# Last group's expert products from resident weights chosen by a register on TensorE, in a fused decoder layer

## The diff under test

Quads of the last group no longer load weights: TensorE reads the four expert numbers into registers and takes the weights from the 16 resident ones, now one tile `wres`, of which the attention's tiles are views. Their rows go to four buffers, made of the two weight buffers. The order of the jobs on each engine, the placement in PSUM and the number of empty last steps are new; the waits of a VectorE or GpSimd job on the one before it go by one semaphore of each engine. The diff, cut:

```diff
+        last_rows = [w[:].rearrange("p (i k) c l o -> p i (k c l o)", i=2)[:, i].rearrange("p (a n) -> p a n", a=4) for w in wblk for i in range(2)]
...
-        qst = [sb(f"qst{i}", [128, NT, NHA, 64], f16) for i in range(2)]
+        wres = sb("wres", [128, NE, CH, 2, C], f16)
+        home = [wres[:, k:k + 2].rearrange("p k c l o -> p (k c l o)") for k in range(0, NE, 2)]
+        qst = [x.rearrange("p (t h s) -> p t h s", t=NT, h=NHA) for x in home[2:4]]
...
+            def load_last(q):
+                g, use = NG - 1, use_of(NG - 1, q)
+                sp.wait_ge(sc_done[g], 16 * 2 * NT * GROUPS[g])
+                sp.wait_ge(f_quad, use_of(g, 0) if q < 4 else use - 3)
+                sp.dma_start_transpose(last_rows[q % 4], ubuf[g % 2][512 * q:512 * q + 512, :]).then_inc(last_in[q % 4], 16)
+
             def load_quad(g, q):
+                if g == NG - 1:
+                    return load_last(q)
...
+            def quad_last(q):
+                g, use = NG - 1, use_of(NG - 1, q)
+                pe.wait_ge(d_tab, g + 1)
+                experts = [pe.eng.value_load(tab_i[0:1, g, 4 * q + k:4 * q + k + 1], min_val=0, max_val=NE - 1) for k in range(4)]
+                psum_free(pe, use, "m")
+                pe.wait_ge(w_res, 16 * NE // 2)
+                pe.wait_ge(last_in[q % 4], 16 * (q // 4 + 1))
+                x = last_rows[q % 4]
+                for k, e in enumerate(experts):
+                    rows, w = bass.ts(k, 128), [[wres[:, bass.ds(e, 1), c, l].rearrange("p e o -> p (e o)") for l in range(2)] for c in range(CH)]
+                    pieces = []
+                    for c in range(CH):
+                        pieces += [(x[:, c, rows], w[c][0]), (x[:, c, rows], w[c][1]), (x[:, CH + c, rows], w[c][0])]
+                    last = split_product(ring_of(use, "m")[:, bass.ts(k, C)], pieces)
+                last.then_inc(f_quad, 1)
+
             def quad(g, q):
+                if g == NG - 1:
+                    return quad_last(q)
```

More of the change, by code:

```diff
@@ L215, in decoder_layer @@
         wx = nc.dram_tensor("wx", (NE, 128, CH * 2 * C), f16, kind="Internal").ap()
[L216 to L220, removed]
+        wx_v = [wres[:, k:k + 2] for k in range(0, NE, 2)]
         ubuf = [nc.dram_tensor(f"ubuf{i}", (MOST * 128, 2 * C), f16, kind="Internal").ap() for i in range(2)]
@@ L548, in body @@
+                expert_store(i, 1)
+                if quad_at(i, 0, False): load_quad(*quad_at(i, 0, False))
+                if join_at(i - 5, 1, False) is not None: reload(join_at(i - 5, 1, False))
                 if join_at(i - 1, 0, False) is not None: reload(join_at(i - 1, 0, False))
+                if quad_at(i - 1, 2, True): load_quad(*quad_at(i - 1, 2, True))
+                expert_load(i, 2)
+                clear_rows(i, 0)
                 if quad_at(i - 1, 1, False): store_quad(*quad_at(i - 1, 1, False))
-                if join_at(i - 2, 0, False) is not None: store_out(join_at(i - 2, 0, False))
@@ L571, in body @@
-                if quad_at(i, 1, True): load_quad(*quad_at(i, 1, True))
-                if l2 and l2.n == B - 1: resident()
-                if quad_at(i, 2, True): load_quad(*quad_at(i, 2, True))
+                if early(by_dma(l2, "qm")): qm_turn(l2, 1)
+                if late(by_dma(l2, "qm")): qm_turn(l2, 1)
+                if late(by_dma(l1, "k")): k_turn(l1, 1)
+                expert_store(i, 2)
+                if join_at(i - 1, 1, False) is not None: store_out(join_at(i - 1, 1, False))
@@ new lines, in body @@
+                if quad_at(i - 1, 1, True): store_quad(*quad_at(i - 1, 1, True))
+                if early(by_dma(l1, "q")): q_turn(l1, 1)
+                if late(by_dma(l1, "q")): q_turn(l1, 1)
+                if join_at(i - 1, 0, True) is not None: store_out(join_at(i - 1, 0, True))
+                if quad_at(i, 0, True): load_quad(*quad_at(i, 0, True))
+                if early(l6) and l6.n < DENSE: keep(l6)
+                if quad_at(i, 1, False): load_quad(*quad_at(i, 1, False))
+                expert_load(i, 3)
@@ L574, in body @@
+                if early(by_dma(l1, "k")): k_turn(l1, 1)
+                if late(by_dma(l1, "qm")): qm_turn(l1, 0)
+                if quad_at(i - 1, 2, True): store_quad(*quad_at(i - 1, 2, True))
+                expert_store(i, 3)
                 if join_at(i - 1, 1, True) is not None: store_out(join_at(i - 1, 1, True))
                 if early(by_dma(l1, "qm")): qm_turn(l1, 0)
+                if join_at(i, 0, True) is not None: reload(join_at(i, 0, True))
+                if quad_at(i, 1, True): load_quad(*quad_at(i, 1, True))
@@ L576, in body @@
+                if quad_at(i - 3, 2, False): load_quad(*quad_at(i - 3, 2, False))
+                if late(by_dma(l0, "k")): k_turn(l0, 0)
                 clear_rows(i, 1)
-                if late(by_dma(l0, "k")): k_turn(l0, 0)
-                if late(l6) and l6.n < DENSE: keep(l6)
-                if join_at(i - 5, 1, False) is not None: store_out(join_at(i - 5, 1, False))
-                if late(by_dma(l0, "q")): q_turn(l0, 0)
-                if quad_at(i - 1, 2, True): store_quad(*quad_at(i - 1, 2, True))
+                if join_at(i, 1, True) is not None: reload(join_at(i, 1, True))
@@ L582, in body @@
+                if join_at(i - 1, 0, False) is not None: store_out(join_at(i - 1, 0, False))
+                if l2 and l2.n == B - 1: resident()
                 if quad_at(i, 0, True): store_quad(*quad_at(i, 0, True))
-                if early(by_dma(l0, "k")): k_turn(l0, 0)
+                if late(l5) and l5.n < DENSE: keep(l5)
                 if l7 and l7.n >= DENSE: send(l7)
-                if join_at(i - 3, 1, False) is not None: reload(join_at(i - 3, 1, False))
             for i in range(STEPS):
@@ L598, in _, with link @@
             chain = {}
-            def link(ins, s, seq, per, key):
-                chain[key] = chain.get(key, 0) % per + 1
-                ins.then_inc(s, 1)
-                pool.wait_ge(s, seq.n * per + chain[key])
+            def link(ins):
+                chain["n"] = chain.get("n", 0) + 1
+                ins.then_inc(pool_link, 1)
+                pool.wait_ge(pool_link, chain["n"])
             g.memset(gbias[:], 0.0)
@@ L676, in p_rstd_step @@
                 rstd(p_rs[:], p_ve[:], p_mv, NT, 1e-5, p_var, b.n + 1,
-                     lambda i: link(i, pool_p, b, 3, "p"), p_rstd, p_off[:])
+                     lambda i: link(i), p_rstd, p_off[:])
             def r_rstd_step(b):
                 rstd(r_rs[:], r_ve[:], r_mv, NT, 1e-5, r_var, b.n + 1,
-                     lambda i: link(i, pool_g, b, 3, "g"), r_rstd, r_off[:])
+                     lambda i: link(i), r_rstd, r_off[:])
             def rotate(b, t):
@@ L757, in body @@
                 l0, l1, l2, l3, l4, l5, l6, l7 = seqs_at(i)
+                if late(l1): rotate(l1, 1)
+                if late(l6): u_low(l6)
+                if join_at(i - 1, 0, True) is not None: collect(join_at(i - 1, 0, True))
                 if early(l1): rotate(l1, 1)
+                if late(l0): p_rstd_step(l0)
+                if late(l5): h_rstd_step(l5)
                 if early(l5): finish_r(l5)
                 if early(l0): p_rstd_step(l0)
-                if i == 0: make_masks()
@@ L769, in body @@
+                if late(l5): finish_r(l5)
+                if late(l4): mask_E(l4)
                 if early(l5): f_rstd_step(l5)
                 if early(l4): mask_E(l4)
-                if i == 0: make_rows()
                 if early(l5): u_low(l5)
                 if part_at(i - 6, 4) is not None: scatter(part_at(i - 6, 4), 4)
+                if late(l5): f_rstd_step(l5)
+                if early(l3): r_rstd_step(l3)
+                if i == 0: make_masks()
                 if part_at(i - 6, 5) is not None: scatter(part_at(i - 6, 5), 5)
-                if i == 1: make_tables()
+                if late(l3): r_rstd_step(l3)
@@ L776, in body @@
+                if i == 0: make_rows()
+                if join_at(i - 5, 1, False) is not None: collect(join_at(i - 5, 1, False))
+                if late(l0): rotate(l0, 0)
                 if early(l0): rotate(l0, 0)
[L777 removed]
                 if part_at(i - 6, 6) is not None: scatter(part_at(i - 6, 6), 6)
[L779 removed]
+                if early(l4): h_rstd_step(l4)
                 if part_at(i - 6, 7) is not None: scatter(part_at(i - 6, 7), 7)
+                if early(l5): f_sum(l5)
@@ L781, in body @@
+                if join_at(i - 1, 1, True) is not None: collect(join_at(i - 1, 1, True))
                 if part_at(i - 6, 8) is not None: scatter(part_at(i - 6, 8), 8)
                 if part_at(i - 6, 9) is not None: scatter(part_at(i - 6, 9), 9)
-                if late(l5): finish_r(l5)
-                if join_at(i - 5, 1, False) is not None: collect(join_at(i - 5, 1, False))
-                if late(l4): mask_E(l4)
-                if join_at(i - 1, 1, True) is not None: collect(join_at(i - 1, 1, True))
@@ L787, in body @@
```

(204 more changed lines are left out.)

382 lines of the change are left out of this document (126 added, 256 removed), and 27 rows, old and new, of the table PLACES.

## What the kernel has to compute

```python
s = softmax(u @ centroids.T + expert_biases)          # 16 experts
topk_vals, topk_idx = top_k(s, 2)                     # two experts a token
xe = einsum('bsd,eod->bseo', u, Wr) + br
routed = einsum('bse,bseo->bso', g_topk, xe)
shared = (einsum('bsd,eod->bso', u, Ws) + sum(bs)) / 2
x = x + u + routed + shared                           # u = layernorm(x)
```

## Baseline

| | before |
|---|---|
| time, median of 3 | 766.63 us (765.83 to 769.02) |
| profiled execution, its own time | 769.33 us |
| its span | 767.6 us |
| TensorE busy | 659.6 us (86%) |
| VectorE busy | 603.1 us (79%) |
| ScalarE busy | 428.8 us (56%) |
| GpSimd busy | 369.7 us (48%) |
| mean granted clock of TensorE | 0.935 |
| DMA | 144.09 MB, 188 GB/s |

### Its profile

The page is one execution under the profiler, slowest core; times in us unless marked ns, Lnnn a source line. Parts: engine busy times, 40 slices in busy tenths (PEclk is TensorE's granted clock), DMA queues, the critical chain, the costliest instruction groups (busy, mean ns, idle before and its releaser), DMA issues.

```text
span 767.6 us, 19079 instructions
## 1 busy us (share of the span) xinstructions
PE 659.6 (86%) x6993; PEld 470.7 (61%) x6993; DVE 603.1 (79%) x1699; ACT 428.8 (56%) x862; POOL 369.7 (48%) x532
## 2 busy tenths in 40 slices
PE   3699897997989798999999999999988647799992
PEld 1355565674657465667776667666656445678882
DVE  4678798899899999989899988888867245585675
ACT  3456866668475658676857585857746315122100
POOL 5412234544253586344456855645436766351063
PEclk9789999899799999999999999999989857899997
DMA  7999996564544277988988979896959977878745
GB/s 190 184 234 256 223 222 174 85 145 105 124 112 97 64 172 160 187 193 179 220 176 215 228 195 215 227 206 145 240 146 217 399 179 240 235 201 204 228 129 159
DMA packets 245905, 144.09 MB, mean 188 GB/s; under 512 B 178594, under 2 KB 222004, under 8 KB 245812
## 3 DMA queue, kind: packets, MB, share of 16 engines
q1 hardware_dynamic: 214612, 114.56, 62.9%
q10 hardware_dynamic: 26208, 14.68, 7.6%
q0 software_dynamic: 4992, 13.64, 5.6%
HBM read 63.41 MB, written 41.16 MB: 136 GB/s over the span
## 4 chain that ended last, share of the span: by engine, by line
PE 39%; DVE 33%; ACT 9%; POOL 8%; issue 8%; DMA 2%; ACTq 1%; DVEq 0%; SPq 0%; POOLq 0%
PE bank L1481 13%; PE ring L1481 11%; DVE qst L1181 5%; POOL ubuf L737 4%; ACT hh L924 2%; PE bank L1578 2%; PE ring L1518 2%; PE ring L1559 2%; PE ring L1554 2%; PE ring L1523 2%; PE ring L1644 2%; DVE gsc L1291 2%; DVE rope_a L1163 1%; DVE acc L1363 1%; DVE wstage L1226 1%
## 5 line engine op out<-in xcount | busy, mean ns | idle before, releaser
L903 ACT ACTIVATE probs<-ring 128x1024 f32<-128x1024 f32 x96 | 96.7, 1018 | 59.5 <-PE ring L1559 58.5
L1181 DVE TENSOR_REDUCE qst<-ring 128x4 f16<-128x1024 f32 (+1 forms) x96 | 115.8, 1219 | 13.5 <-PE ring L1523 13.2
L687 POOL TENSOR_TENSOR rot<-rope_a,rope_b 128x512 f32<-128x512 f32 x32 | 41.7, 1303 | 90.3 <-DVE rope_b L1164 79.1
L1481 PE MATMUL ring<-wblk,blkT 128*128 128x256 f16 x600 | 72.7, 281 | 1.9 <-DVEq L50 1.9
L1481 PEld LDWEIGHTS ring<-wblk,blkT 128*128 128x128 f16 x600 | 59.5, 101 | 13.3 <-issue 2.6
L737 POOL DMA_INDIRECT ubuf<-urow,slot_i x52 | 52.2, 1004 | 17.7 <-issue 14.3
L1578 PE MATMUL bank<-probs,v 128*32 128x128 f32 x1536 | 56.5, 280 | 0.7 <-ACT probs L903 0.6
L1518 PE MATMUL ring<-causal,identb 128*128 128x256 bf16 x256 | 46.8, 287 | 10.0 <-ACT probs L903 3.9
L1481 PE MATMUL bank<-wqkv_h,xT_h 128*128 128x512 f16 (+1 forms) x128 | 43.8, 342 | 10.6 <-ACT v L897 3.8
L1363 DVE SCALAR_TENSOR_TENSOR acc<-ring,gd,acc 128x256 f32<-128x256 f32 x96 | 39.7, 476 | 16.5 <-PE ring L1481 16.2
L752 POOL DMA_INDIRECT yg<-ybuf,slot_i x40 | 40.2, 1005 | 22.9 <-issue 9.8
(11 more groups left out here) (217 smaller groups left out, 1722.8 us busy)
## 6 DMA issues: line engine op xcount, KB each, us to landing
wblk<-wx SPq DMA_DIRECT2D x100, 256.0 KB
ybuf<-estage SPq DMA_DIRECT2D x25, 512.0 KB, 4.7
ubuf<-urow SPq DMA_DIRECT2D x12, 768.0 KB, 5.2
estage<-in_WrT SPq DMA_DIRECT2D x16, 256.0 KB, 3.5
wx<-wblk SPq DMA_DIRECT2D x16, 256.0 KB, 3.1
xin<-in_x ACTq DMA_DIRECT2D x14, 256.0 KB, 2.7
xres<-in_x ACTq DMA_DIRECT2D x14, 256.0 KB, 3.8
ctx<-in_ctx ACTq DMA_DIRECT2D x14, 256.0 KB, 2.8
```

The costliest lines, as they stand in the source:

```text
L687: g.tensor_tensor(rot[:].rearrange("p s h d -> p (s h d)"), rope_a[:], rope_b[:], ALU.add).then_inc(p_rot, 1)
L903: a.activation(probs[j % PB][:], ring_of(b.n, f"t{j}")[:], ACT.Exp, scale=DA ** -0.5).then_inc(e_done, 1)
L1181: v.tensor_reduce(to, src[:].rearrange("p (r k q) -> p r k q", r=2, q=keys), axis=AX.X, op=ALU.max, negate=True).then_inc(m_done, 1)
L1481: last = m.matmul(dst, lhsT, rhs, start=k == 0, stop=k == len(pieces) - 1)
```

## Measured

The edit cost 1.9% of the run time.

The changed kernel takes 781.53 us (median of 10 runs, 778.26 to 784.84), the kernel before 766.62 us (10 runs beside it): 1.019 times as long, 95% interval 1.016 to 1.022. It is 14.9 us slower, where 757 us was forecast.

What follows compares the result with a forecast made beforehand. GpSimd's serial scatters were taken to hold the end, with TensorE full in the middle. 766.6 - 11 (order) - 1.5 (loads) + 2.5 (registers) = about 756.6 us; predicted 757, range 743 to 772.

Steps and rivals of the forecast that it cites:

- TensorE is full in the middle: Middle of the run: TensorE is full and its matmuls are unchanged, so the new job order there is worth little.
- GpSimd's twenty scatters hold the end: Behind 590 us: finish_r and mask_E placed after eight scatters start that chain 15.2 us sooner, worth 10 to 12 us.
- the loads that go: Last group: 36 weight loads, 9.4 MB, about 40 us of DMA, go; the chain names none, so 1 or 2 us gained.
- the registers cost 2 to 3: Last group's nine quads: four register loads and addresses each on TensorE's in-order queue cost 2 to 3 us in all.
- The rival: Last group: each quad stops TensorE about 2 us, 18 in all, scatter chain returns only 10: 775 us; chance of slower 0.22.
- the expert weights land in time: Before the first of the last group's quads: the 16 resident experts must have landed; there is room under the scatters.
- the tail behind the last dense sum: After the last dense sum at 753.06 us: fin, store, reload and fin stay the same.

## Afterwards

### Why the prediction was wrong

**The main cause.** In the new order GpSimd's job `f_sum` (1.44 us a sequence) stands where it, and the GpSimd jobs queued behind it, run while VectorE does the small operations of `select`, the job that builds the gates of the two chosen experts. The kernel loses its 15 us by this, in the middle of the run (between the last exponentials of the fourth and of the last sequence), and not in the last group's quads. The new order with the old, loaded quads took 782.0 us, the new quads with the old order 765.9, the kernel before 766.6. And with nothing but `f_sum` of sequences 0 to 12 moved ahead, to a place where GpSimd is idle and VectorE in long reductions, the changed kernel falls from 781.5 to 760.2 us.

How it does so is seen in one step of the changed kernel's timeline (start, us, engine, line, operation; the rows of GpSimd, of `select` on VectorE, and of TensorE's o_n transposes, which turn the attention's output, with the idle time before them in brackets):

```profile
219.41 1.44 POOL L723 TENSOR_TENSOR acc<-u_t,x 128x512 f32<-128x512 f32 x1
...
220.06 0.82 DVE L1289 CAST idxf<-idx 128x4 f32<-128x4 uint32 x1
...
220.81 1.27 POOL L689 TENSOR_TENSOR rot<-rope_a,rope_b 128x512 f32<-128x512 f32 x1
220.91 1.25 DVE L1294 TENSOR_TENSOR pick<-iota,idxf 128x64 f32<-128x64 f32 x1
...
222.38 1.27 POOL L711 TENSOR_TENSOR x<-hh,onorm_bc 128x512 f32<-128x512 f32 x1 [0.30 <-ACT hh L912]
...
222.56 1.14 DVE L1298 TENSOR_TENSOR gate<-picked 128x32 f32<-128x32 f32 x1
...
223.73 1.32 POOL L713 TENSOR_TENSOR x<-x,x 128x512 f32<-128x512 f32 x1
...
223.96 1.14 DVE L1302 SCALAR_TENSOR_TENSOR gate<-gate 128x32 f16<-128x32 f32 x1
...
224.66 0.44 PE L1561 MATMUL bank<-ident,o_n 128*128 128x128 f32 x2 [1.03 <-ACT gates_b L924]
...
226.81 0.44 PE L1561 MATMUL bank<-ident,o_n 128*128 128x128 f32 x2 [1.34 <-DVE o_n L1177]
```

and in the timeline of the kernel with f_sum moved:

```profile
210.82 1.27 POOL L689 TENSOR_TENSOR rot<-rope_a,rope_b 128x512 f32<-128x512 f32 x1 [0.42 <-DVE kst L1158]
211.01 1.11 DVE L1289 CAST idxf<-idx 128x4 f32<-128x4 uint32 x1
...
212.15 0.23 DVE L1294 TENSOR_TENSOR pick<-iota,idxf 128x64 f32<-128x64 f32 x1
...
212.78 0.19 DVE L1298 TENSOR_TENSOR gate<-picked 128x32 f32<-128x32 f32 x1
...
213.00 0.19 DVE L1301 TENSOR_SCALAR gate<-gate 128x64 f16<-128x64 f32 x1
213.23 0.19 DVE L1302 SCALAR_TENSOR_TENSOR gate<-gate 128x32 f16<-128x32 f32 x1
...
215.62 0.44 PE L1561 MATMUL bank<-ident,o_n 128*128 128x128 f32 x2 [1.04 <-ACT gates_b L924]
...
216.00 0.39 PE L1561 MATMUL bank<-ident,o_n 128*128 128x128 f32 x2
```

A VectorE operation of 0.19 to 0.23 us that meets one of GpSimd's tensor operations ends with it, after 0.8 to 1.3 us. In the changed kernel it then meets the next, four times in a row: from the cast to the last gate 5.0 us (220.06 to 225.10) instead of 2.4 (211.01 to 213.42). Each of the first four steps of the middle has these four meetings. The Trainium skill states the rule behind this ("SBUF — State Buffer", section "SBUF: two separate sides"): VectorE and GpSimd share a port pair, which whoever comes first keeps for its whole instruction; it matters for VectorE operations in a 2-port mode, and for those with two SBUF inputs against a GpSimd operation that reads SBUF. By that rule each meeting costs the rest of the GpSimd operation; the trace agrees, the cast ending at 220.88 and f_sum at 220.85.

In the kernel before, `f_sum` met small operations too, but in six steps of the middle two others (gsc, of the job `top_two` ahead of `select`); `select` then began between two GpSimd jobs, and at most its last two gates met them:

```profile
218.33 1.27 POOL L721 TENSOR_TENSOR acc<-u_t,x 128x512 f32<-128x512 f32 x1
...
218.51 2.35 DVE L1291 TENSOR_SCALAR gsc<-top,exrec 128x2 f32<-128x2 f32 x2
...
219.56 1.27 POOL L687 TENSOR_TENSOR rot<-rope_a,rope_b 128x512 f32<-128x512 f32 x1
...
221.43 0.17 DVE L1301 CAST idxf<-idx 128x4 f32<-128x4 uint32 x1
221.63 0.23 DVE L1306 TENSOR_TENSOR pick<-iota,idxf 128x64 f32<-128x64 f32 x1
...
222.48 1.15 DVE L1313 TENSOR_SCALAR gate<-gate 128x64 f16<-128x64 f32 x1
```

So what the new order adds is not that f_sum meets small operations at all, but that `select` runs under it and then under the rotate and x jobs behind it. In three later steps of the changed kernel (at 336, 371 and 407 us) only the cast and the next operation are stretched, as the x jobs no longer meet `select`. Take every VectorE operation of the middle that lasts over 0.3 us longer than the lower quartile of its own form, and add up the excess: 35.7 us in the kernel before, 25.2 in the new quads with the old order, 52.0 in the changed kernel (61 operations) and 33.4 with f_sum moved. Of this `select` has 13.0 us in the kernel before, 27.7 in the changed one and 11.3 with f_sum moved. The 33 of the 61 whose own length is 0.17 to 0.22 us all end within 0.1 us of the end of a GpSimd operation. VectorE's busy time of the middle fell by the same 18.6 us (404.03 to 385.45) with f_sum moved.

TensorE, which waits for VectorE's results, then has gaps, and its clock falls behind them. In the changed kernel there are two gaps of some 1.0 and 1.3 us in a step before the o_n transposes, the second because VectorE makes o_n behind `select`, and at 150.5, 188.0, 229.0 and 304.1 us the granted clock falls to half (the 1.2 GHz level) behind such a pair, for 6.8 to 10.2 us each. With f_sum moved the first gap is still there in three steps (from 149.1, 181.8 and 214.6 us), the second is not, and the clock stays full; in the one step that has both (286.6 and 288.1 us) it falls, at 291.5 us for 6.8 us. Over the middle the clock is 0.94, and 0.99 with f_sum moved. As an estimate, length x (1 - clock) is 454.1 x 0.06 = 27 against 432.2 x 0.01 = 4 us, a difference of 23 us where the middle shrank by 21.9. By this estimate the stretching starts it, and nearly all of the time is then paid in half-speed matmuls; no run held the clock and changed the stretching alone. The Trainium skill ("TensorE: Matmul & The Clock Gate", section "HAM oscillation — how this bites in real kernels") counts throttled time x (1 - 1.2/2.4) as the loss; with the 54.6 and 10.2 us at the 1.2 GHz level that the two traces have in the middle this would be an estimated 22.2 us, in agreement.

Not parted: the move of f_sum also lets GpSimd's jobs behind it start 1.4 us sooner, and in the step shown it is those jobs that three of the four meetings are with. What of the 21 us is f_sum's own meeting, what the earlier start of the others, and what simply the earlier results of GpSimd, was not tried alone.

**Point by point.**

- *That TensorE is full in the middle and keeps its matmuls there, so that the new order is worth little there.* This step failed, and it alone decides the sign. TensorE was busy 405.6 of 438.7 us, but VectorE 386.9, and GpSimd's order against VectorE's was the thing to check. The middle grew by 15.4 us; against the new quads with the old order it grew by 25.8 (428.3 to 454.1).
- *That GpSimd's twenty scatters hold the end, and finish_r and mask_E (the jobs that make x and the mask of the late sequences) ahead of twelve of them give 10 to 12 us.* Not borne out for that reason. The x job did start 20.5 us sooner after the last exponential (14.0 instead of 34.5 us), but u_low, which makes the low half of the rows, only 7.6 us sooner, the first quad of the last group 7.2 (44.3 instead of 51.5), the second 3.4 (56.8 instead of 60.2) and the last 3.7 (134.0 instead of 137.7); the end as a whole is 1.0 us shorter. That is a sum of two things: with the new quads the new order as a whole shortened the end by 10.2 us (193.3 to 183.1), about the size forecast, and with the old order the new quads had made it 9.2 longer (184.1 to 193.3). But the scatters' place alone did not do it: with GpSimd's new order alone in the old one the end grew from 193.3 to 198.1 us. Which part of the order shortened the end stays open. That ScalarE's 19.3 us wait for r_off vanished was true, and no gain of time can be laid to it.
- *That the loads that go are worth 1 or 2 us and the registers cost 2 to 3.* Both sizes were off. With the experts fixed in the program and no register read the kernel took 772.5 us, 9.1 less than with registers. What the loads are worth hangs on the order: loaded quads in the new order took 782.0 us, as TensorE waited 19.0 us for weights, so there going without them gave back about those 9 us; in the kernel before it waited for none, and the new quads made the end 9.2 us longer.
- *The rival, that each quad stops TensorE for 2 us, 18 in all, and the time is 775 us.* The direction was right and the mechanism there (gaps of 0.7 to 3.2 us, 12.9 us in eight), at half the price, and paid for by the loads. It is not why the kernel is slower: the new quads with the old order took 765.9 us.
- *That the expert weights land in time, and the tail behind the last dense sum is the same.* Both held; from the last dense sum (764.83) to the end it is 13.0 us against 14.5.

### What to carry to other kernels

A new job order moves not only who waits for whom but which engines run at once. Where VectorE and GpSimd both do elementwise work, read the durations of one and the same small operation across the trace: if they come in two sizes (here 0.2 and 1.2 us), look what GpSimd was doing, and which of its jobs queue up behind that one, and move it under VectorE operations that keep their length. Before a change is judged by its headline part, run the order alone and the part alone: here the two cost 15 us and nothing. Then read the parts by stretch as well: the "nothing" of the new quads was an end 9.2 us longer beside a middle 10.4 us shorter.

### What the runs showed that was not expected

- A GpSimd job of 1.44 us in each of 13 sequences, 19 us in all on an engine busy 47%, was worth 21 us by its place alone in one order and 2.7, not clear of noise, in another.
- By the estimate above TensorE's clock made most of that price: in the middle 54.6 us at half speed became 10.2, with TensorE's own idle time nearly the same (30.9 and 26.7 us).
- What it is worth to go without the weight loads hung on the order of the jobs: TensorE waited 19.0 us for weights with the new order and loaded quads, and not at all in the last group of the kernel before.
- Four register reads on TensorE with the address arithmetic of 24 matmuls cost 1.0 us a quad net. In the trace four such reads took from 657.5 to 661.3 us in TensorE's queue, partly under matmuls already issued.
- Moving two TensorE jobs away from the place where TensorE waited moved the waits with them: those for o_n vanished, those for VectorE's reductions rose from 5.9 to 14.8 us.
